# GpSimd's wait ahead of its last two additions of a head pair, and six PSUM banks for the shared units behind the routed slots

## The chip, the cores and the metric

One core of one Trainium2 chip runs the kernel. The metric is the device time of one execution in microseconds (us), as the median of several executions. The engines are named as in the profile: TensorE is PE (PEld its weight loads), VectorE is DVE, ScalarE is ACT, GpSimd is POOL, and SyncE is SP, which here only issues DMAs.

## The reference: what is computed

All is float32. For x of shape (2, 1024, 256) and a context of shape (2, 64, 256):

```
x = x + layer_norm(attention(ctx, layer_norm(x), mask) @ Wo)
x = x + ffn(layer_norm(x))
```

The attention has 8 heads of 64. Queries come from the 1024 rows of x, keys and values from the same rows and, with a mask, from the 64 context rows; q and k are normalised to unit length and scaled, and the softmax takes `q k * 8`. The feed-forward part has one shared unit and sixteen routed ones:

```
shared = (silu(x @ w1) * (x @ w2)) @ w3          # inner size 1024
routed = sum over the 2 best of 16 experts e of
         gate_e * (silu(x @ w1_e) * (x @ w2_e)) @ w3_e   # inner size 256
```

## The kernel before, in words

Each engine has its own program, written out by hand, and semaphores tie them. A `wait_ge(sem, n)` holds everything behind it on that engine.

**Stages.** First come the projections and norms (to some 107 us of the span). Then the attention over eight head pairs (PAIRS = 8; from some 107 to 475 us). Then the output projection, the norms and the routing beside the first shared units. Then the other shared units up to unit 21 (to 618 us), the 47 routed slots (NS = 47; to 755 us), and at last the ten shared units 22 to 31, with the routed results gathered and added meanwhile.

**A head pair.** A pair has 18 score tiles of 128 keys by 512 queries for two heads, handled in six phases of three tiles (`SCORED`). For each tile TensorE makes the scores (line 965) into two banks and adds the negated row maxima by one more pair of matmuls (line 970, with `neg_max`). ScalarE takes the exponential into `prob` (line 1331). TensorE weighs the values with it (lines 985 and 990). Two of the score tiles share one buffer (each is half the partitions), so a pair has 17 held tiles, numbered 0 to 16, and `prob` is a ring of six buffers: ScalarE writes held tile n + 6 over held tile n once it is weighed and added.

**The row sums.** The held tiles are added up per query half into `acc`. GpSimd does most of it, in the order of its queue: held tiles 0 to 5, then for the right half 9 and 10 together (`add_first`, line 715), 8, the left half's `tail` (`add_last`, line 729), 11, 12, 13 and 14 (`add_more`, line 723), and the right half's `tail`. VectorE adds two tiles directly into `tail` (`add_two`, line 1578), once in the middle of a pair (6 and 7) and once at its end (15 and 16). The semaphore `tail_ready` counts VectorE's additions, TAILS = 3 in a pair; `summed` counts GpSimd's. TensorE then sums `acc` over the partitions (`total_pair`, line 1001) in the first phase of the next pair, and GpSimd's first addition of the next pair waits for that.

**VectorE at the end of a pair.** Its queue holds `negate` (line 1561), the `tail` addition (line 1578), and then the next pair's `keep_neg`: it multiplies the transposed maxima, in a bank, with `own_tile` into `neg_max` (line 1569). TensorE transposes the maxima (line 944), turns four query tiles (line 908), makes the scores of the first tile (line 965), and then needs `neg_max` for line 970. After that VectorE makes `q_lo` (line 1539) and the maxima of the next pair (line 1549). The last pair is added up in another way and is not in the loop that the change edits; ahead of its first addition GpSimd adds a bias to `xres` twice (line 704).

**Shared units.** A unit n (32 of them, SU = 8 for each of NG = 4 groups of 512 tokens) has a hidden part, 8 matmuls of 128x512 into a pair of banks (`hidden`, line 1150); a SiLU on ScalarE (line 1416); a product on VectorE that frees the bank pair (line 1702, `hid_ready`); and a down part, 8 matmuls that add into banks 4 and 5 over the eight units of a group (`down`, line 1165). After the last unit of a group VectorE adds banks 4 and 5 to `x2` (`add_shared`, line 1711). BREAK = 22 is the first unit behind the slots and WIDE = 13 the first that rotates over three bank pairs ahead of them. Which pair a unit takes and after which unit a down part comes:

```
        if n < WIDE or n >= BREAK:
            return n % 2
        return (3, WIDE % 2, (WIDE + 1) % 2)[(n - WIDE) % 3]
...
        return (n - 2,) if WIDE < n < BREAK else (n - 1,)
```

A slot uses banks 0 to 3 and, for its result, banks 6 and 7; ScalarE copies the result out and counts `yo_ready` (line 1436).

**Behind the slots.** GpSimd gathers the two routed results of each of 16 token tiles by indirect DMA (line 798, two issues for a tile) into three buffers; the gather of tile n waits for the combine of tile n - 3. VectorE does, unit by unit:

```
        for n in range(BREAK, SU * NG):
            shared_product()
            while done < min(NT, 2 * (n - BREAK) - 1):
                combine(done)
                done += 1
```

`combine` is two operations (line 1894). `shared_product` is the product, and for the first unit of a group it is followed at once by `add_shared` of the group before, which waits for `ysh_made` of that group's last down part. At the end come `add_shared` of the last group and the last store, which ScalarE issues (line 1454).

Of the kernel before, what the change touches and what calls it, by code (L numbers as in the profile page):

```python
# [53 lines left out]
NS = (TOP * NT * P + E * (P - 1)) // P  # L54
# [6 lines left out]
BOTH = TQ  # L61
# [12 lines left out]
LEFT_TAIL, TAILS = 2, 3  # L74


def wait(eng, sem, value):

    if isinstance(value, int) and value <= 0:
        return  # L80
    eng.wait_ge(sem, value)


def build(nc, x, ctx, mask, ln_x_w, ln_x_b, ln_l_w, ln_l_b, wq, wkv, q_scale, k_scale, wo,
# [6 lines left out]
    def sem(name):  # L91
        return es.enter_context(nc.semaphore(name))
# [150 lines left out]
    summed, tail_ready, o_ready = sem("summed"), sem("tail_ready"), sem("o_ready")  # L243
# [20 lines left out]
    rsil_ready, rg_ready, ry_made, yo_ready = sem("rsil_ready"), sem("rg_ready"), sem("ry_made"), sem("yo_ready")  # L264
# [43 lines left out]
    def added(i):  # L308

        return ADDED if i + 1 < PAIRS else LAST_ADDED  # L310

    def probs_to(i, k):

        return 2 * (SLOTS * i + k + (k >= BOTH) + 1)
# [57 lines left out]
    def made_to(u):  # L372

        return sum(k[0] not in ("o", "y") for k in ring_order[:u + 1])
# [61 lines left out]
    BREAK = SU * GB - SU // 4  # L436
    WIDE = COUNT_AT + 3
# [2 lines left out]

    def hidden_pair(n):

        if n < WIDE or n >= BREAK:
            return n % 2
        return (3, WIDE % 2, (WIDE + 1) % 2)[(n - WIDE) % 3]

    def hidden_bank(n, w):

        return bank[2 * hidden_pair(n) + w]

    def down_after(n):

        if n == BREAK - 1:
            return range(n - 2, n + 1)
        if n == SU * NG - 1:
            return range(n - 1, n + 1)
        if n in (0, WIDE, BREAK):
            return ()
        return (n - 2,) if WIDE < n < BREAK else (n - 1,)

    def beside(n):

# [179 lines left out]
    def _(pool):  # L642
# [68 lines left out]
        def add_first(i, c, s):  # L711

            n = HELD * i + s
            pool.wait_ge(probs_ready, probs_to(i, s + 1))
            g.tensor_tensor(acc[:, c, :, :], prob[:, n % PROBS, :, :], prob[:, (n + 1) % PROBS, :, :],  # L715
                            ALU.add).then_inc(summed, 1)

        def add_more(i, c, s, rows=slice(0, P)):

            n = HELD * i + s  # L720
            pool.wait_ge(probs_ready, probs_to(i, s))
            pool.wait_ge(summed, SUMS * i + added(i)[s] - 1)
            g.tensor_tensor(acc[rows, c, :, :], acc[rows, c, :, :], prob[rows, n % PROBS, :, :], ALU.add).then_inc(summed, 1)  # L723

        def add_last(i, c, tails, done):

            pool.wait_ge(tail_ready, TAILS * i + tails)
            pool.wait_ge(summed, SUMS * i + done - 1)
            g.tensor_tensor(acc[:, c, :, :], acc[:, c, :, :], tail[:, :, :], ALU.add).then_inc(summed, 1)

        for i in range(PAIRS - 1):
            if i:
                pool.wait_ge(ring_made, made_to(ring_at[("sums", i - 1)]))
            add_first(i, 0, 0)
            for s in range(2, 6):
                add_more(i, 0, s)
            add_first(i, 1, BOTH + 1)
            add_more(i, 1, BOTH, HIGH)
            add_last(i, 0, LEFT_TAIL, LEFT_SUMMED)
            for s in range(BOTH + 3, BOTH + 7):  # L740
                add_more(i, 1, s)
            add_last(i, 1, TAILS, SUMS)

        pool.wait_ge(c_loaded, 48)
# [59 lines left out]
    def _(pe):  # L804
# [335 lines left out]
        def hidden(g, u):  # L1140
            n = SU * g + u
            if n == WIDE:
                pe.wait_ge(placed, 1)
            elif WIDE < n < BREAK:
                pe.wait_ge(hid_ready, n - 2)
            else:
                wait(pe, hid_ready, n - 1)
            for w in range(2):
                for k in range(DK):
                    last = mm_(hidden_bank(n, w)[:, :], w12s[:, k, w, u * P:(u + 1) * P],  # L1150
                               xfT[:, k, bass.ds(g * GR, GR)], start=(k == 0), stop=(k == DK - 1))
            last.then_inc(hid_made, 1)
# [19 lines left out]
        def shared(n):  # L1172

            g, u = divmod(n, SU)
            if u == 0:
                pe.wait_ge(xf_moved, 2 * g + 2)
            now, last = beside(n), beside(n - 2)
            if last == TQ - 1:
                route()
                turn_logits()  # L1180
            if now is not None and now <= EARLY:
                now = None
            if n == 1:
                pe.wait_ge(y_used, EARLY + 1)
            if n == COUNT_AT:
                count_tokens()
            hidden(g, u)
            if now is not None:
                project_o(now)
            for m in down_after(n):  # L1190
                down(*divmod(m, SU), beside(m) if m < n else None)
# [748 lines left out]
```

## Time and profile before

| what | us |
|---|---|
| median of 3 runs | 813.23 |
| lowest, highest | 812.81, 813.81 |
| the profiled execution's own time | 817.73 |
| its span, first to last instruction | 816.0 |
| TensorE busy (matmuls) | 796.0 (98%) |
| VectorE busy | 500.2 (61%) |
| ScalarE busy | 343.7 (42%) |
| GpSimd busy | 342.4 (42%) |

The mean granted TensorE clock is 0.995 of full speed. Times in the rows are microseconds from the start of the span, durations in groups are nanoseconds where marked so. In a timeline row a start, a duration, the engine, the line, the operation and what it writes and reads are followed by a count when like instructions are merged, and in square brackets by the idle time of the engine before it and what ended that. The ends of matmuls are modelled, and their rows overlap: the start of the next one says more than the end of the last. What lies outside the span of the profiled execution is 817.73 - 816.0 = 1.73 us.

### The profile page before, as it was taken

Reading aid. Unit: us, or ns where it says so; the run is one execution under the profiler, and the core shown is the slowest. Engines: PE = TensorE matmul, PEld = TensorE weight load, DVE = VectorE, ACT = ScalarE, POOL = GpSimd, SP = SyncE. Lnnn points to the kernel's source line nnn. Section 1 sums busy time; section 2 is a strip of 40 time slices with the busy share of each in tenths; the row PEclk is TensorE's granted clock in tenths of the full one; section 3 lists DMA queues with packets and bytes.
Section 4 is the critical chain, followed back from the end, with each engine's and each line's share of the span. In section 5 each row is a group of like instructions: output and inputs, shape, how many; then the busy total and the mean of one; then the engine's idle time right before and its main releaser. Section 6 shows DMA issues by size and latency. Waiting matters only on the chain.

```text
span 816.0 us, 13063 instructions
## 1 busy us (share of the span) xinstructions
PE 796.0 (98%) x4368; PEld 486.3 (60%) x4369; DVE 500.2 (61%) x925; ACT 343.7 (42%) x647; POOL 342.4 (42%) x252
## 2 busy tenths in 40 slices
PE   8999999999999999999999989999999999999987
PEld 4444355554555555455544547756558999999544
DVE  4887867777786878687776845647113333333334
ACT  3555456655655666566555321121112333333110
POOL 2100045868695876858596133203560000000563
PEclk9999999999999999999999999999999999999998
DMA  3105700000101010000020102781522223232343
GB/s 117 40 26 186 234 1 1 2 27 1 29 1 27 1 27 1 8 21 1 27 65 27 27 27 77 227 268 67 181 96 64 92 90 91 90 95 71 94 132 98
DMA packets 52838, 56.27 MB, mean 69 GB/s; under 512 B 9258, under 2 KB 47796, under 8 KB 52788
## 3 DMA queue, kind: packets, MB, share of 16 engines
q1 hardware_dynamic: 49556, 47.10, 18.5%
q0 software_dynamic: 3072, 8.39, 3.1%
q8 instruction: 29, 0.48, 0.3%
q14 instruction: 21, 0.17, 0.1%
q10 hardware_dynamic: 160, 0.14, 0.1%
HBM read 36.86 MB, written 18.67 MB: 68 GB/s over the span
## 4 chain that ended last, share of the span: by engine, by line
PE 88%; issue 6%; DVE 2%; ACT 2%; POOL 1%; DMA 0%; POOLq 0%; ACTq 0%; DVEq 0%
PE bank L1150 13%; PE bank L965 12%; PE bank L990 11%; PE bank L836 11%; PE bank L1215 10%; PE bank L1165 7%; PE bank L924 6%; PE bank L1224 5%; PE bank L970 4%; PE bank L1058 2%; PE bank L908 2%; ACT prob L1331 1%; PE bank L1205 1%; PE bank L985 1%; PE bank L1001 1%
## 5 line engine op out<-in xcount | busy, mean ns | idle before, releaser
L1331 ACT ACTIVATE prob<-bank,zero 128x512 f32<-128x512 f32 x256 | 161.2, 685 | 77.1 <-PE bank L970 74.8
L1549 DVE TENSOR_REDUCE mx<-bank 128x1 f32<-128x512 f32 x256 | 164.3, 686 | 43.4 <-PE bank L924 42.1
L723 POOL TENSOR_TENSOR acc<-acc,prob 128x1024 f32<-128x1024 f32 (+1 forms) x67 | 166.8, 2490 | 9.6
L990 PE MATMUL bank<-prob,vn 128*64 128x512 f32 x512 | 121.1, 602 | 0.0
L1150 PE MATMUL bank<-xfT,w12s 128*128 128x512 f32 x256 | 116.0, 598 | 0.8 <-ACT xfT L1392 0.8
L798 POOL DMA_INDIRECT slot_result<-slot_results,posi x32 | 30.8, 962 | 165.2 <-DMA slot_results<-yo 148.1
L1215 PE MATMUL bank<-xsT,w_slot 128*128 128x128 f32 x752 | 91.9, 275 | 1.0 <-ACT xsT L1426 1.0
L1215 PEld LDWEIGHTS bank<-xsT,w_slot 128*128 128x128 f32 x752 | 89.2, 191 | 6.0 <-ACT xsT L1426 1.6
L715 POOL TENSOR_TENSOR acc<-prob 128x1024 f32<-128x1024 f32 x16 | 41.4, 2587 | 121.5 <-ACT prob L1331 102.4
L1150 PEld LDWEIGHTS bank<-xfT,w12s 128*128 128x128 f32 x256 | 49.1, 193 | 50.8 <-issue 49.2
L1416 ACT ACTIVATE hidden_units<-bank 128x512 f32<-128x512 f32 x32 | 19.0, 597 | 135.4 <-PE bank L1150 123.4
L1165 PE MATMUL bank<-w3s,hidden_units 128*128 128x256 f32 x256 | 62.9, 388 | 5.4 <-DVE hidden_units L1702 5.4
L990 PEld LDWEIGHTS bank<-prob,vn 128*64 128x64 f32 x512 | 32.2, 136 | 58.7 <-issue 41.1
L970 PE MATMUL bank<-neg_max,ones_r 64*128 64x512 f32 x288 | 58.8, 400 | 4.1 <-DVE neg_max L1569 4.0
L924 PE MATMUL bank<-k_hi,q_hi 64*128 64x512 f32 x256 | 61.6, 474 | 1.0 <-DVE mx L1549 0.8
L965 PE MATMUL bank<-q_hi,k_hi 64*128 64x512 f32 x288 | 62.6, 427 | 0.0
L1165 PEld LDWEIGHTS bank<-w3s,hidden_units 128*128 128x128 f32 x256 | 48.8, 194 | 22.9 <-issue 11.0
L1877 DVE TENSOR_TENSOR rgT<-hidden_units,bank 128x256 f32<-128x256 f32 x47 | 19.8, 422 | 68.0 <-ACT hidden_units L1431 68.0
L1702 DVE TENSOR_TENSOR hidden_units<-hidden_units,bank 128x512 f32<-128x512 f32 x32 | 21.9, 687 | 62.3 <-issue 35.2
L965 PE MATMUL bank<-q_hi,k_lo 64*128 64x512 f32 x288 | 57.5, 391 | 0.0
L965 PE MATMUL bank<-q_lo,k_hi 64*128 64x512 f32 x288 | 57.4, 390 | 0.0
L924 PEld LDWEIGHTS bank<-k_hi,q_hi 64*128 64x128 f32 x256 | 24.5, 183 | 52.5 <-DVE mx L1549 25.4
(177 smaller groups left out, 1117.9 us busy)
## 6 DMA issues: line engine op xcount, KB each, us to landing
w12r<-in_L_ffn_routed_w SPq DMA_DIRECT2D x32, 256.0 KB
slot_rows<-zrow SPq DMA_DIRECT2D x47, 128.0 KB, 1.9
xsl<-slot_rows SPq DMA_DIRECT2D x47, 128.0 KB, 2.0
slot_results<-yo SPq DMA_DIRECT2D x47, 128.0 KB, 1.7
w3r<-in_L_ffn_routed_w SPq DMA_DIRECT2D x16, 256.0 KB
rec<-row_sum_reciprocals SPq DMA_DIRECT2D x30, 128.0 KB, 2.9
xin<-in_x SPq DMA_DIRECT2D x16, 128.0 KB, 2.1
w12s<-in_L_ffn_shared_w SPq DMA_DIRECT2D x2, 1024.0 KB, 7.1
```

Of the source, the lines that this page charges most:

```text
L715: g.tensor_tensor(acc[:, c, :, :], prob[:, n % PROBS, :, :], prob[:, (n + 1) % PROBS, :, :], ALU.add).then_inc(summed, 1)
L723: g.tensor_tensor(acc[rows, c, :, :], acc[rows, c, :, :], prob[rows, n % PROBS, :, :], ALU.add).then_inc(summed, 1)
L836: last = mm_(dst[:, :], xT_of(n, c)[:, k, :], wqkv[:, k, j * INNER:(j + 1) * INNER], start=(k == 0), stop=(k == DK - 1))
L924: mm_(two[h][:, :], q_hi[p][rows, t * P:(t + 1) * P], k_hi[p][rows, c * QC:(c + 1) * QC], start=True, stop=True).then_inc(ring_made, 1)
L965: mm_(two[h][:, :], lhs[rows, keys], rhs[rows, queries], start=(lhs is k_hi[p] and rhs is q_hi[p]), stop=False)
L970: mm_(two[h][:, :], ones_r[rows, :], neg_max[rows, queries], start=False, stop=True) .then_inc(scores_made, 1)
L990: last = mm_(o_bank(i, c)[rows, :], vn[:, kt, b, (2 * j + h) * DH:(2 * j + h + 1) * DH], prob[:, n % PROBS, h, :], start=(s == 0), stop=(s ...
L1150: last = mm_(hidden_bank(n, w)[:, :], w12s[:, k, w, u * P:(u + 1) * P], xfT[:, k, bass.ds(g * GR, GR)], start=(k == 0), stop=(k == DK - 1))
L1165: last = mm_(bank[4 + j // 2][:, (j % 2) * D:(j % 2 + 1) * D], hbuf[:, u % 4, j * P:(j + 1) * P], w3s[:, u, :], start=(u == 0 and j % 2 == ...
L1215: last = mm_(bank[2 + p][:, j * P:(j + 1) * P], w_slot[:, p, k, j * P:(j + 1) * P], xsT[:, p, k, :], start=(k == 0), stop=(k == DK - 1))
L1331: a(prob[rows, held % PROBS, h, :], bank[2 * (n % 2) + h][rows, :], ACT.Exp, bias=bias[rows, :])\
L1549: v.tensor_reduce(mx[:, h, t, c:c + 1], ring_bank(u)[:, :], AX.X, ALU.max).then_inc(ring_used, 1)
```

## The change

GpSimd's loop over the first seven pairs waits for all three of VectorE's `tail` additions of the pair ahead of held tile 13 (BOTH + 5); before, it waited for the third one ahead of its last addition only. Behind the slots, units 22 to 31 rotate over three pairs of banks (0 and 1, 2 and 3, 6 and 7) in place of two; a down part comes two units after its hidden part, three of them come after unit 31, and unit 24 first waits until the last slot result has been copied out of banks 6 and 7.

```
     def hidden_pair(n):
 
-        if n < WIDE or n >= BREAK:
+        if n >= BREAK:
+            return (0, 1, 3)[(n - BREAK) % 3]
+        if n < WIDE:
             return n % 2
         return (3, WIDE % 2, (WIDE + 1) % 2)[(n - WIDE) % 3]
 
@@ down_after(n)
         if n == BREAK - 1:
             return range(n - 2, n + 1)
         if n == SU * NG - 1:
-            return range(n - 1, n + 1)
-        if n in (0, WIDE, BREAK):
-            return ()
-        return (n - 2,) if WIDE < n < BREAK else (n - 1,)
+            return range(n - 2, n + 1)
+        if n in (0, WIDE, WIDE + 1, BREAK, BREAK + 1):
+            return {WIDE + 1: (n - 2,)}.get(n, ())
+        return (n - 2,) if n > WIDE else (n - 1,)
 
@@ GpSimd, for i in range(PAIRS - 1)
             add_last(i, 0, LEFT_TAIL, LEFT_SUMMED)
-            for s in range(BOTH + 3, BOTH + 7):
-                add_more(i, 1, s)
+            add_more(i, 1, BOTH + 3)
+            add_more(i, 1, BOTH + 4)
+            pool.wait_ge(tail_ready, TAILS * (i + 1))
+            add_more(i, 1, BOTH + 5)
+            add_more(i, 1, BOTH + 6)
             add_last(i, 1, TAILS, SUMS)
 
@@ TensorE, hidden(g, u)
             if n == WIDE:
                 pe.wait_ge(placed, 1)
-            elif WIDE < n < BREAK:
+            elif n > WIDE and n != BREAK:
                 pe.wait_ge(hid_ready, n - 2)
             else:
                 wait(pe, hid_ready, n - 1)
+            if n == BREAK + 2:
+                pe.wait_ge(yo_ready, NS)
```

## Rows read from the trace of the kernel before

**Rows 1.** Windows: one pair's stretch; busy us per engine (instructions), clock, DMA share, GB/s

```profile
319.50:364.30 44.80, 44.13 (x297) 22.98 (x295) 35.09 (x54) 27.24 (x45) 32.55 (x14) 1.00 0.05 13
```

**Rows 2.** Waits of TensorE: us in total, times, longest

```profile
PE bank L970 <- DVE neg_max L1569: 4.0, 6, 0.7
```

**Rows 3.** Timeline at the end of the fifth pair, all engines

```profile
327.09 2.91 DVE L1578 TENSOR_TENSOR tail<-prob 128x1024 f32<-128x1024 f32 x1 [0.65 <-ACT prob L1331]
...
329.03 0.50 PE L965 MATMUL bank<-q_hi,k_hi 64*128 64x512 f32 x2
...
329.92 0.68 DVE L1569 TENSOR_TENSOR neg_max<-bank,own_tile 128x512 fp32r<-128x512 f32 x1
...
330.65 0.50 PE L970 MATMUL bank<-neg_max,ones_r 64*128 64x512 f32 x2 [0.67 <-DVE neg_max L1569]
...
333.90 1.27 ACT L1331 ACTIVATE prob<-bank,zero 128x512 f32<-128x512 f32 x2 [0.21 <-PE bank L970]
...
336.67 1.06 PE L1001 MATMUL bank<-acc,ones_r 128*32 128x512 f32 x8
```

**Rows 4.** Timeline in the middle of the same pair, all engines

```profile
305.48 1.21 DVE L1578 TENSOR_TENSOR tail<-prob 128x1024 f32<-128x1024 f32 x1
...
307.50 0.69 DVE L1569 TENSOR_TENSOR neg_max<-bank,own_tile 128x512 fp32r<-128x512 f32 x1 [0.81 <-PE bank L944]
307.83 0.50 PE L965 MATMUL bank<-q_hi,k_hi 64*128 64x512 f32 x2
...
308.62 0.41 PE L970 MATMUL bank<-neg_max,ones_r 64*128 64x512 f32 x2
```

**Rows 5.** Timeline of GpSimd at the end of the fifth pair: held tiles 13, 14, tail

```profile
326.55 2.36 POOL L723 TENSOR_TENSOR acc<-acc,prob 128x1024 f32<-128x1024 f32 x1
...
329.06 3.19 POOL L723 TENSOR_TENSOR acc<-acc,prob 128x1024 f32<-128x1024 f32 x1
...
332.39 2.39 POOL L729 TENSOR_TENSOR acc<-acc,tail 128x1024 f32<-128x1024 f32 x1
```

**Rows 6.** Chain that ended last, behind the slots: start, us, what

```profile
769.10 3.43 PE bank L1150 x8
772.53 1.73 PE bank L1165 x8
...
789.74 4.68 PE bank L1150 x8
...
795.78 0.04 issue
795.82 2.44 PE bank L1165 x8
798.26 4.68 PE bank L1150 x8
```

**Rows 7.** Timeline of VectorE behind the slots

```profile
769.14 1.29 DVE L1711 TENSOR_TENSOR x<-bank,x 128x512 f32<-128x512 f32 x2 [0.41 <-issue]
770.52 2.00 DVE L1894 SCALAR_TENSOR_TENSOR x<-slot_result,gate,x 128x256 f32<-128x256 f32 x4
...
776.10 1.04 DVE L1894 SCALAR_TENSOR_TENSOR x<-slot_result,gate,x 128x256 f32<-128x256 f32 x2 [1.25 <-DMA slot_result<-slot_results,posi]
```

**Rows 8.** Timeline of GpSimd behind the slots: first issues of tiles 4 and 11

```profile
771.83 0.95 POOL L798 DMA_INDIRECT slot_result<-slot_results,posi  x1 [3.05 <-DVE x L1894]
...
789.54 0.94 POOL L798 DMA_INDIRECT slot_result<-slot_results,posi  x1 [0.30 <-issue]
```

**Rows 9.** Timeline of TensorE at the end of the first pair

```profile
150.28 0.49 PE L965 MATMUL bank<-q_hi,k_hi 64*128 64x512 f32 x2
...
151.38 0.49 PE L970 MATMUL bank<-neg_max,ones_r 64*128 64x512 f32 x2
```

**Rows 10.** Timeline of GpSimd at the start of the last pair

```profile
427.56 2.39 POOL L715 TENSOR_TENSOR acc<-prob 128x1024 f32<-128x1024 f32 x1 [0.63 <-PE bank L1001]
```

**Rows 11.** Timeline of VectorE: the last addition

```profile
811.59 0.69 DVE L1711 TENSOR_TENSOR x<-bank,x 128x512 f32<-128x512 f32 x1 [0.17 <-PE bank L1165]
```

## The prediction

> **What bounds the kernel now.** I read the share of each engine in stretches first, then who waits for whom, then the timeline at the two places that the change touches, then the chain that ended last.
>
> In one head pair's stretch TensorE is busy 44.13 us of 44.80, VectorE 35.09 and GpSimd 32.55 [rows 1]. So TensorE sets the pace, and an edit on GpSimd is worth only what TensorE waits for. The list of waits holds six of the neg_max matmul (line 970) for VectorE's neg_max, 4.0 us in total, none over 0.7 [rows 2]; the chain that ended last has one more place, a halt behind the slots.
>
> The first belongs to the end of a pair. VectorE's tail addition (line 1578) starts at 327.09 and takes 2.91 us; neg_max follows it, so TensorE, whose scores of the next pair began at 329.03, starts the neg_max matmul only at 330.65, 1.62 us later [rows 3]. In the middle of the same pair the same addition takes 1.21, neg_max starts 0.33 ahead of the scores, and the matmul comes 0.79 after them [rows 4]. What differs is GpSimd: at the pair's end it is inside an addition of its own from 326.55 to 328.91, and the next one, beside which VectorE's runs, takes 3.19 in place of 2.4 [rows 5]. VectorE's excess of 1.70 is about the rest of GpSimd's addition (328.91 - 327.09 = 1.82): the two additions exclude each other.
>
> The halt, in the shared units behind the slots, is not a property of that stage. Elsewhere in it the chain is matmuls alone, 3.43 us for a unit's hidden part and 1.73 for its down part. From 789.74 on it has 4.68, a halt until 795.82, 2.44 and 4.68 up to 802.94 [rows 6]. Undisturbed, 3.43 + 1.73 + 3.43 would have ended at 798.33. The halt and the slower clock after it cost 4.61 us. This profiled execution took 817.73 us, the median is 813.23: a difference of 4.5. I take it that the executions timed have no such halt, and work with 817.73 - 4.61 = 813.1 for the profile, 813.2 for the median.
>
> **The change, part by part.**
>
> *GpSimd's wait ahead of held tile 13* (seven pair ends). It removes no work. GpSimd ends held tile 12 at 326.55 less the gap, before VectorE starts at 327.09 [rows 3, 5], so VectorE finds it idle: 1.21, end at 328.30. neg_max then hangs on its transpose, at 329.03 - 0.33 = 328.70, and ends at 329.39; the matmul needs it at 329.03 + 0.79 = 329.82 [rows 3, 4]. TensorE gains 330.65 - 329.82 = 0.83.
> What is queued behind the wait: tiles 13 and 14, the tail's addition, then the next pair's first, and for them wait the exponentials that reuse the buffers and the sums (line 1001). GpSimd restarts at 328.30 plus a handover; the rows bound it by 0.04 (VectorE to TensorE, [rows 6]) and 0.3 (a combine, from 770.52 on and 1.04 long, to the gather issue at 771.83, [rows 7, 8]); I take 0.10, nearer the plain one. Three additions, 2.51 from start to start and 2.39 for the last [rows 5]: 328.40 + 5.02 + 2.39 = 335.8. The sums started at 336.67 and would now like to at 335.84 [rows 3]: met by a hair, so I count 0.82 per end. The exponential of the next pair's tile 2, at 333.90 now, wants tile 13's addition, done by 330.8; covered by over 2 us. The queues of SP and the DMAs follow the sums and shift with them.
> First pair end: the matmul comes 151.38 - 150.28 = 1.10 after the scores [rows 9]: 1.10 - 0.79 = 0.31. Sum: 6 x 0.82 + 0.31 = **-5.2 us**. Bounds: the waits alone, 6 x 0.67 + 0.15, say 4.2 (4.0 of it in [rows 2]); at most 0.93 each if the exponentials behind the matmul catch up as well, 5.9.
> By the Trainium skill, Perfetto Trace Analysis, Optimization Strategy, one looks for the gaps between slices on the engine that is optimized; by gaps the sum is 4.2 and the forecast one us higher. I keep the start-to-start difference, since the ends of matmuls are modelled.
>
> At the last of these ends two additions to xres stand in GpSimd's queue ahead of the last pair's first addition, which then waits 0.63 for the sums [rows 10]. The tail's addition ends 335.8 - 334.8 = 1.0 later [rows 5], the sums come 0.8 earlier: GpSimd enters the last pair 1.0 + 0.8 - 0.6 = 1.2 us late against TensorE. Nothing waits for these additions at once: the exponentials reuse the first buffer only six tiles on, by the order of the code. Counted as nothing; if the cover is gone, up to 1.2.
>
> *Six banks behind the slots.* Nothing is computed less. Hidden units of 22 on rotate over three bank pairs, a down part comes two units after its hidden part instead of one. TensorE has no waits there without the halt [rows 6], so the deeper lag buys nothing: 0. The new wait for the last slot result is met: hidden parts 22 and 23, 6.9 us, lie before it.
> What the lag moves: the last down part of group 2 (unit 23) now comes behind hidden 24 and hidden 25, one hidden part (3.43) later. VectorE's order is written out: product 24, then the two additions of group 2 (line 1711), then the combines. They stand at 769.14 and 770.52 now [rows 7], so they go to 772.57 and 773.95. Queued behind: combines 1 and 2, product 25 (not needed by TensorE before its down part, covered), and for combine 1 waits GpSimd's gather of tile 4, which started at 771.83 [rows 8]: now 775.26. From there GpSimd issues without a break: seven tiles from 771.83 to 789.54, 2.53 each [rows 8]. Gather 15 starts at 775.26 + 11 x 2.53 = 803.1. Gather 4 began at 771.83 and its combine at 776.10 [rows 7, 8]: 4.27 to landing. Combine 15 at 807.4, 1.04 long; then 0.1 and the two last additions, 1.29 [rows 7]: 809.8. The kernel before, without the halt, ended its last addition at 811.59 + 0.69 - 4.61 = 807.7 [rows 11]. So **+2.1 us**. Bounds: 0, if the gathers have as much slack as they lose; 3.43, if all of the delay reaches the end.
>
> Sum: 813.2 - 5.2 + 2.1 = **810.1**.
>
> **Rivals.**
> 1. *The gathers' delay is hidden.* For: the last combine stands behind product 31 in VectorE's order now, so the gathers had some slack. Against: I count that slack at 1.3, and 3.43 is lost. Time 813.2 - 5.2 = 808.0. Chance 0.12.
> 2. *GpSimd becomes the bound of the pair's end* (ends on the slower side). Place: the sums. If only one of the three moved additions takes 3.19 again [rows 5], they end at 336.6 and the sums come no earlier than now: part one gives 0, part two stays, 815.3. It decides from the point where the three take over 8.2 us in place of 7.4; if all take 3.19, the sums come 1.6 late seven times, 826.7. For: TensorE and GpSimd are due at the same tenth. Against: neg_max ran its usual 0.68 beside the 3.19 [rows 3], so VectorE's later work holds nobody. Chance 0.08, a share of it for a wait that changes nothing, as GpSimd is idle soon enough by only 0.7 us.
> The Trainium skill, SBUF — State Buffer, Who interferes with whom, has it that a VectorE instruction with two SBUF inputs excludes a GpSimd one that reads SBUF, for the whole instruction, and that one with a single SBUF input does not; neg_max and the maxima read a bank, so by that rule the three additions run free, as the 0.68 has it.
> 3. *A smaller gain.* Handover and additions cost 0.15 more per end, and the gathers' delay reaches the end whole: 813.2 - 4.2 + 3.4 = 812.4. Chance 0.10.
> 4. *The halt is in every execution*, and the lag of two units (two hidden and two down parts, about 10 us less silu and product) covers it: 813.2 - 5.2 + 2.1 - 4.6 = 805.5. Against: 817.73 next to 813.23. Chance 0.04.
>
> **The numbers.** My forecast has 0.66; its own range is 808.6 to 811.8 (part one 4.2 to 5.9, part two 1.3 to 2.8). With rival 1 whole and most of rival 3 the range is 807.7 to 812.5. What a measurement can tell from no change is 0.2%, 1.6 us: faster is below 811.6, slower above 814.8. Faster 0.82 (forecast, rivals 1 and 4), same 0.10 (rival 3), slower 0.08 (rival 2).
>
> **What the profile after would show.** Fifteen tail additions of 1.21 and none over 1.3; no wait of line 970 over 0.2; GpSimd idle for some 2 us ahead of held tile 13, then three additions of 2.4; sums every 44.0 us in place of 44.8. Behind the slots: VectorE idle for over 5 us ahead of line 1711; gather 4 later by 3.4 us, counted from the first gather; an end that hangs on a gather, not on a down matmul. Wrong would be: sums that wait for GpSimd by more than 0.1 us, additions of 2.6 or more behind the wait, or last additions that follow the last down part at once.

## The result

The changed kernel takes 809.95 us in the median of 22 runs (808.64 to 813.73), the kernel before in the same rounds 812.67 (811.05 to 814.20, 22 runs). The ratio is 0.9969, 95% interval 0.9961 to 0.9977: 2.7 us less in the median. The forecast was 810.1, a gain of 3.1 from a median that stood at 813.2 then. Of all runs told of here one, 824.07 us of the kernel before, is in a slower state of the chip, and the ratios leave it out.

### The profile page after: what moved, and what is told of

The parts are those of the page before. It is cut to its first block, busy times and chain, and to the rows that moved or that the text cites. A ratio compares the mean times of both kernels' runs of the same rounds, so it can differ in the third digit from the quotient of the medians.

```text
span 809.1 us, 13063 instructions
## 1 busy us (share of the span) xinstructions
PE 792.4 (98%) x4368; PEld 484.5 (60%) x4369; DVE 487.6 (60%) x925; ACT 343.3 (42%) x647; POOL 336.9 (42%) x252
## 3 DMA queue, kind: packets, MB, share of 16 engines
q1 hardware_dynamic: 49556, 47.10, 18.8%
## 4 chain that ended last, share of the span: by engine, by line
PE 77%; POOL 10%; issue 6%; DVE 3%; ACT 2%; DMA 1%; POOLq 1%; DVEq 0%; ACTq 0%
PE bank L970 11%; PE bank L1222 10%; PE bank L1157 10%; PE bank L841 10%; PE bank L995 9%; PE bank L1172 5%; PE bank L929 5%; PE bank L1231 5%; POOL acc L725 4%; PE bank L975 3%; POOL acc L731 2%; POOL slot_result L803 2%; PE bank L1063 2%; PE bank L913 2%; ACT prob L1338 1%
## 5 line engine op out<-in xcount | busy, mean ns | idle before, releaser
L725 POOL TENSOR_TENSOR acc<-acc,prob 128x1024 f32<-128x1024 f32 (+1 forms) x67 | 162.3, 2422 | 23.2 <-DVE tail L1585 14.6
L841 PE MATMUL bank<-wqkv,xT 128*128 128x512 f32 x112 | 50.4, 596 | 0.9 <-ACT xT L1266 0.5
```

What stands on the lines that cost most here:

```text
L841: last = mm_(dst[:, :], xT_of(n, c)[:, k, :], wqkv[:, k, j * INNER:(j + 1) * INNER], start=(k == 0), stop=(k == DK - 1))
```

## The profile after

The profiled execution took 810.81 us, its span is 809.1. The page's first part, which answers to the table of before:

```profile
span 809.1 us, 13063 instructions
...
PE 792.4 (98%) x4368; PEld 484.5 (60%) x4369; DVE 487.6 (60%) x925; ACT 343.3 (42%) x647; POOL 336.9 (42%) x252
```

VectorE is busy 12.6 us less than before with the same 925 instructions, and GpSimd 5.5 less: no work was removed, so what each spends less is time in which an instruction of its own is held up. The line numbers have moved: line 965 of before (the scores) is 970 now, 970 is 975, 1001 is 1006, 1578 is 1585, 1569 is 1576, 723 is 725, 729 is 731, 1711 is 1718, 1894 is 1901 and 798 is 803.

The end of the fifth pair, on all engines (timeline, answers to [rows 3]):

```profile
325.15 1.22 DVE L1585 TENSOR_TENSOR tail<-prob 128x1024 f32<-128x1024 f32 x1 [0.69 <-ACT prob L1338]
...
326.76 0.69 DVE L1576 TENSOR_TENSOR neg_max<-bank,own_tile 128x512 fp32r<-128x512 f32 x1 [0.38 <-PE bank L949]
327.08 0.50 PE L970 MATMUL bank<-q_hi,k_hi 64*128 64x512 f32 x2
...
327.89 0.40 PE L975 MATMUL bank<-neg_max,ones_r 64*128 64x512 f32 x2
...
334.03 1.06 PE L1006 MATMUL bank<-acc,ones_r 128*32 128x512 f32 x8
```

The tail addition takes 1.22 in place of 2.91; neg_max now waits for its transpose (line 949) and not for VectorE's own queue; the neg_max matmul starts 0.81 after the scores, where it was 1.62. The sums start at 334.03.

GpSimd at the same place (timeline, answers to [rows 5]): held tiles 13 and 14, and the tail.

```profile
326.45 2.39 POOL L725 TENSOR_TENSOR acc<-acc,prob 128x1024 f32<-128x1024 f32 x1 [2.02 <-DVE tail L1585]
...
328.98 2.40 POOL L725 TENSOR_TENSOR acc<-acc,prob 128x1024 f32<-128x1024 f32 x1
...
331.53 2.36 POOL L731 TENSOR_TENSOR acc<-acc,tail 128x1024 f32<-128x1024 f32 x1
```

It is idle for 2.02 us, starts 0.08 after the tail addition, and ends at 333.89. TensorE's sums follow 0.14 later, and in place of the wait for neg_max [rows 2] the list has a short one for GpSimd, at four of the seven ends:

```profile
PE bank L1006 <- POOL acc L731: 0.6, 4, 0.2
```

From sums to sums it is 44.14 us now (157.44 at the end of the first pair, 422.31 at that of the seventh), 44.83 before (157.41 to 426.39).

Behind the slots, VectorE (timeline, answers to [rows 7, 11]):

```profile
762.27 0.69 DVE L1709 TENSOR_TENSOR hidden_units<-hidden_units,bank 128x512 f32<-128x512 f32 x1 [1.17 <-ACT hidden_units L1423]
768.53 1.29 DVE L1718 TENSOR_TENSOR x<-bank,x 128x512 f32<-128x512 f32 x2 [5.57 <-PE bank L1172]
769.91 2.00 DVE L1901 SCALAR_TENSOR_TENSOR x<-slot_result,gate,x 128x256 f32<-128x256 f32 x4
...
802.75 1.05 DVE L1901 SCALAR_TENSOR_TENSOR x<-slot_result,gate,x 128x256 f32<-128x256 f32 x2 [0.78 <-DMA slot_result<-slot_results,posi]
803.89 1.29 DVE L1718 TENSOR_TENSOR x<-bank,x 128x512 f32<-128x512 f32 x2
```

and GpSimd, the first issues of gathers 4 and 15 (answers to [rows 8]):

```profile
771.23 0.94 POOL L803 DMA_INDIRECT slot_result<-slot_results,posi  x1 [5.43 <-DVE x L1901]
...
798.79 0.95 POOL L803 DMA_INDIRECT slot_result<-slot_results,posi  x1 [0.30 <-issue]
```

VectorE stands 5.57 us ahead of the two additions of group 2, with combines 1 and 2 behind them; GpSimd therefore stands 5.43 us ahead of gather 4. From there it never stops, and the last combine waits for gather 15. The chain that ended last runs through it, where it ran through down matmuls before [rows 6]:

```profile
798.79 0.95 POOL slot_result L803
799.74 0.30 issue
800.04 2.69 DMA slot_result<-slot_results,posi
802.73 0.03 issue
802.75 0.48 DVE x L1901
```

From the first hidden part of unit 22 (751.14) to the end of the last addition it is 54.04 us. Before it was 755.19 to 812.28, 57.09, with the halt, and 52.48 when its 4.61 are taken off.

## The experiments

Seven kernels ran on two chips, four more on a third. The times of a kernel are compared with runs of the kernel before on the same chip. The ratios are not those of the two medians (for the wait alone these would give 0.9953, not 0.9973); where the two disagree, or the scatter hides a difference, the interval and the profiles decide.

**The wait alone.** The kernel before, with this edit and no other:

```
-            for s in range(BOTH + 3, BOTH + 7):
-                add_more(i, 1, s)
+            add_more(i, 1, BOTH + 3)
+            add_more(i, 1, BOTH + 4)
+            pool.wait_ge(tail_ready, TAILS * (i + 1))
+            add_more(i, 1, BOTH + 5)
+            add_more(i, 1, BOTH + 6)
```

> The kernel before with GpSimd's wait ahead of held tile 13 alone. My theory (GpSimd's and VectorE's additions exclude each other; the bank part only delays the gathers): the changed kernel lost 1.6 us behind the slots, from the first hidden part to the last addition 54.04 us in place of 52.48 without the halt, so this one is faster than before by 4.0 to 4.3 us (ratio 0.995), faster than the changed kernel by 1.5, every tail addition takes 1.2, the sums come every 44.14 us. Rival (the two parts need each other, as the deeper lag hides something of the first): no faster than the changed kernel, 2.7 us off.

Median 812.12 (808.47 to 818.70, 12 runs) against 815.95 (811.07 to 824.07, 35 runs), 3.8 us less; ratio 0.9973, interval 0.9941 to 1.0004, too wide to tell it from no change, or from the 2.7 us of the changed kernel. The profile has the sums every 44.16 us, tail additions of 1.22, and 52.49 us behind the slots. So the first part gives the same here as in the changed kernel, and the stage behind the slots is 1.55 us shorter. That this stage takes 52.49 without a halt was only an inference until here.

**The banks alone.** The changed kernel with the loop of before on GpSimd.

> The changed kernel with GpSimd's wait taken back. My theory: slower than before by 1.6 us (ratio 1.002), pair ends every 44.8 us as before, the stage behind the slots as in the changed kernel: VectorE's two additions of group 2 wait over 5 us, and gather 4 starts about 6 us after the end of gather 3. Rival (the lag buys something in runs where ScalarE or VectorE is late): the same as before or faster by up to 1.

Median 816.71, ratio 1.003 (1.000 to 1.0061): on the slower side, as expected, but the interval reaches no change. The profile shows it: sums every 44.83 us, and 54.02 behind the slots. VectorE's row there:

```profile
770.41 1.29 DVE L1715 TENSOR_TENSOR x<-bank,x 128x512 f32<-128x512 f32 x2 [5.57 <-PE bank L1169]
```

The same 5.57: this delay belongs to the second part alone. In the profiles the two parts add up, and neither needs the other.

**The combines first.** The changed kernel, with VectorE's order changed at unit 24:

```
             if n == SU * GB:
                 product(GB, 0)
...
             while done < min(NT, 2 * (n - BREAK) - 1):
                 combine(done)
                 done += 1
             if n == SU * GB:
                 v.drain()
                 add_shared(GB - 1)
```

> The changed kernel, but VectorE makes combines 1 and 2 ahead of the two additions of group 2. My theory (the loss is the gather of tile 4 behind that wait): gather 4 starts right behind gather 3, the last addition waits for the last down part, and the kernel is faster than the changed one by 1.5 us, as fast as the wait alone (4.1 off the kernel before). Rival (the loss comes of the three down parts in a row at the end, with the last product just ahead of them): no better than the changed kernel.

Median 810.17, ratio 0.9946 (0.9921 to 0.9971), as against 0.9973 (0.9941 to 1.0004) for the wait alone: not told apart by the times. Gather 4 follows gather 3 at once, with no wait for a combine:

```profile
766.99 0.95 POOL L803 DMA_INDIRECT slot_result<-slot_results,posi  x1 [0.30 <-issue]
768.24 0.95 POOL L803 DMA_INDIRECT slot_result<-slot_results,posi  x1 [0.30 <-issue]
```

VectorE's additions of group 2 still come late (3.07 idle ahead of them), the three down parts still stand in a row at the end, and the stage takes 52.49. So the 1.55 us were the gathers behind that wait, and not the row of down parts.

**Three bank pairs, no lag.** The changed kernel with `down_after` of before.

> The changed kernel with three bank pairs behind the slots but each down part one unit after its hidden part, as before. My theory: the banks alone cost and bring nothing, the loss is the order of the down parts, so 4.1 us faster than before, like the wait alone. Rival (the bank pair 6 and 7, or its wait for the last slot result, costs): as slow as the changed kernel or slower.

Median 810.46, ratio 0.9959 (0.9935 to 0.9983); 52.49 behind the slots, as with two bank pairs. The banks cost and bring nothing; the lag does the harm.

Its profile, though, spans 810.7 us, 4 more than the wait alone, and so does not fit. Two stretches from sums to sums hold the difference. One that is short and one that is long (windows; busy us per engine, then clock, DMA share, GB/s):

```profile
245.35:289.46 44.11, 43.97 (x295) 23.05 (x296) 33.44 (x53) 27.24 (x45) 31.78 (x13) 1.00 0.05 13
289.46:335.44 45.98, 44.07 (x295) 23.08 (x296) 35.49 (x53) 27.25 (x45) 31.49 (x13) 1.00 0.05 13
```

VectorE is busy 2.05 us more in the long one. The timeline in the middle of that pair:

```profile
310.70 2.36 POOL L717 TENSOR_TENSOR acc<-prob 128x1024 f32<-128x1024 f32 x1 [7.58 <-ACT prob L1338]
310.73 2.88 DVE L1613 TENSOR_TENSOR on<-o_raw,rec 128x512 f32<-128x512 f32 x1
...
314.58 0.49 PE L929 MATMUL bank<-k_hi,q_hi 64*128 64x512 f32 x2 [1.75 <-DVE k_lo L1546]
```

and the same place in the profile of the wait alone:

```profile
310.25 0.68 DVE L1609 TENSOR_TENSOR on<-o_raw,rec 128x512 f32<-128x512 f32 x1
310.26 2.91 POOL L715 TENSOR_TENSOR acc<-prob 128x1024 f32<-128x1024 f32 x1 [7.61 <-ACT prob L1334]
```

VectorE's division by the row sums (line 1606 of before) and GpSimd's first addition of the right half (line 715) start within 0.03 us of each other. In one outcome the division takes its 0.68 and GpSimd 2.91 in place of 2.4, which costs next to nothing. In the other GpSimd takes 2.36, the division 2.88 in place of 0.68, k_lo is late, and TensorE waits 1.75 us. It looks like the exclusion of the pair's end over again, as a race that either can win, and VectorE loses here. The recorded starts don't quite tell who wins: where VectorE lost, GpSimd stands 0.02 or 0.03 ahead, but in the wait alone it stands 0.02 ahead at 221.95 and VectorE won. The profile of the wait alone has no pair lost, that of the combines first has two, this one two, and the one without the additions of tiles 13 and 14 (below) has one; in those of the kernel before and of the changed one all six divisions take 0.68.

**The wait one addition later,** ahead of held tile 14, bank part left out.

> The kernel before with GpSimd's wait ahead of held tile 14 in place of 13 (one addition later), bank part left out. My theory (VectorE's tail addition waits for the end of the GpSimd addition that is under way): tile 13's addition is under way when VectorE wants to start, so the tail addition still takes 2.9 us and neg_max is as late as before: the same as before within 0.5 us (GpSimd then adds tile 14 in 2.4 in place of 3.2 but later, so nothing is won or lost). Rival (it is the addition that starts after VectorE's, tile 14's, that slows it): the tail addition takes 1.2 to 1.5 and the kernel gains 3 us or more.

Median 812.56 against 812.67, ratio 1.0012 (0.9985 to 1.0040). The tail addition still takes 2.87 to 2.95 at six of the seven ends. The rows at the fifth:

```profile
326.41 2.89 DVE L1581 TENSOR_TENSOR tail<-prob 128x1024 f32<-128x1024 f32 x1 [0.66 <-ACT prob L1334]
...
329.38 2.39 POOL L723 TENSOR_TENSOR acc<-acc,prob 128x1024 f32<-128x1024 f32 x1 [1.16 <-DVE tail L1581]
```

Tile 14's addition is now alone and takes 2.39, and the tail addition takes 2.89 beside tile 13's. So what VectorE waits for is the addition under way when it wants to start, tile 13's.

**The wait one addition earlier,** ahead of held tile 12, bank part left out.

> The kernel before with GpSimd's wait ahead of held tile 12 (one addition earlier than the change has it), bank part left out. My theory (the sums are the next bound; with three additions behind the wait they are met within 0.15 us): four additions lie behind it, so the sums come 2.5 us later than with the wait at 13 at each of seven ends, the kernel is slower than before by 7 x (2.5 - 0.65) = 13 us (ratio 1.016), tail additions 1.2. Rival (something else holds the sums, the additions have slack): the gain of 4 us stays.

Median 833.38 against 812.67, ratio 1.0259 (1.0242 to 1.0276). The direction is as expected and the size is not: 20.7 us in place of 13. The sums do wait for GpSimd, as long as expected:

```profile
PE bank L1004 <- POOL acc L729: 18.5, 7, 2.6
```

but a pair's stretch shows a second cost, a clock below full speed:

```profile
350.44:398.30 47.86, 45.23 (x297) 24.32 (x298) 32.23 (x53) 27.16 (x44) 31.71 (x13) 0.96 0.04 12
```

Shorter windows put it just behind the wait that ended at 350.44 (the granted clock is the third number from the end):

```profile
352.00:354.00 2.00, 2.00 (x12) 1.54 (x10) 1.29 (x2) 0.27 (x2) 1.98 (x1) 0.50 0.01 1
354.00:356.00 2.00, 2.00 (x16) 1.65 (x14) 1.45 (x3) 1.47 (x3) 1.88 (x1) 0.73 0.06 10
356.00:358.00 2.00, 2.00 (x16) 1.03 (x14) 1.29 (x3) 2.00 (x4) 1.86 (x2) 1.00 0.01 1
```

The granted clock is at its lower level, 1.2 GHz, for some 3 us, and TensorE is busy 45.2 us a pair in place of 44.0. Seven times 1.2 is some 8 us; with the 13 expected that comes to about the 20.7 measured. That the clock is all of the rest is worked out so, not measured apart.

**Without the two additions.** The kernel before; of tiles 13 and 14 only one column each is added, so the kernel leaves nearly all of them out of the row sums and its result is not the reference's.

> The kernel before with the additions of held tiles 13 and 14 cut to one column each in seven pairs, so the row sums leave those two tiles out; no wait is added, the bank part is left out. It shows the pair end with neither the exclusion nor GpSimd as the next bound. My theory: tail additions 1.2, no wait of TensorE for neg_max or for the sums, 44.0 us from sums to sums in place of 44.14 with the wait, so 1.0 us faster than the wait alone (5.1 off the kernel before). Rival (the gain per end is 0.68 for another reason than GpSimd's lateness, as an exponential that comes as late): the same as the wait alone, 44.14 between the sums.

Median 806.56, 6.1 us less; ratio 0.9937 (0.9907 to 0.9967). Where no race is lost, it is 43.91 to 43.95 us from sums to sums (one stretch has 45.75). So without GpSimd as the next bound a pair's end gains 0.90 us, with it 0.69.

**The order fixed.** The kernel before with the wait ahead of tile 13, and:

```
+            if i:
+                pool.wait_ge(o_ready, 2 * i - 1)
             add_first(i, 1, BOTH + 1)
```

> The kernel before with GpSimd's wait ahead of held tile 13 and one more: in pairs 1 to 6 GpSimd's first addition of the right half (held tiles 9 and 10) waits for VectorE's division by the row sums (line 1606), which starts within 0.02 us of it. In three profiles so far GpSimd came first at one or two of six pairs, the division took 2.9 in place of 0.68, and that pair 1.85 us longer. My theory (the start that is first decides, and this scatters the executions): with the order fixed no division is long, the executions lie within 1 us, and the median is 808.5, the lowest times of the wait alone, on whatever chip. Rival (the scatter of the executions is something else): as wide as before, 808 to 818.

Median 807.64 (806.85 to 809.12, 5 runs) against 812.46 (810.52 to 816.86, 16 runs); ratio 0.9940, interval 0.9926 to 0.9953. Its rows in the middle of the fifth pair:

```profile
311.19 0.68 DVE L1611 TENSOR_TENSOR on<-o_raw,rec 128x512 f32<-128x512 f32 x1
311.79 0.99 DVE L1544 SCALAR_TENSOR_TENSOR k_lo<-bank,qks,k_hi 128x512 fp32r<-128x512 f32 x2
311.94 2.38 POOL L715 TENSOR_TENSOR acc<-prob 128x1024 f32<-128x1024 f32 x1 [8.34 <-DVE on L1611]
```

All six divisions take 0.68, and GpSimd's addition 2.38. The median is below the 808.5 expected; the runs lie within 2.3 us, not within 1. So the race was part of the scatter at most.

**The changed kernel with the order fixed.**

> The changed kernel with the same order fixed. My theory: 1.6 us slower than the wait with the order (the gathers' delay, now without the scatter), 810.1. Rival (the bank part costs nothing in the median): within 0.5 us of it.

Median 809.69 (809.19 to 811.43), ratio 0.9965 (0.9951 to 0.9979): 2.05 above the one before in the median, for 1.6 expected; the slowest of its runs with the wait and the order took 809.12, the fastest here 809.19. Behind the slots it is 54.07 against 52.49. The bank part's cost stands without the race as well.

**The order fixed and nothing else.**

> The kernel before with the same order fixed and no other edit. My theory: the lowest times of the kernel before, 811.5 to 812.5, without its scatter; 4.0 to 4.3 us slower than the wait with the order. Rival (the wait ahead of tile 13 mostly shifts the race, not the pair's end): the difference is below 2 us.

Median 813.80 (812.45 to 816.33, 11 runs), ratio 1.0018 (1.0008 to 1.0029), 6.2 above the wait with the order. I had this wrong: it is slower than the kernel before. GpSimd starts its half of the pair 0.76 after the division in place of with it, is later at the pair's end, and the tail addition waits longer, 3.10 in place of 2.91 (here the fifth pair's):

```profile
327.35 3.10 DVE L1580 TENSOR_TENSOR tail<-prob 128x1024 f32<-128x1024 f32 x1 [0.46 <-ACT prob L1333]
```

Sums come every 45.06 us. The runs still scatter over 3.9 us, so the race is not all of the scatter.

**The division always last.** The kernel before; in pairs 1 to 6 VectorE waits for GpSimd's addition first:

```
+                        if i and more:
+                            dve.wait_ge(summed, SUMS * i + 6)
                         if i:
                             divide(2 * i - 2)
```

> The kernel before with the race always lost: in pairs 1 to 6 VectorE's division waits until GpSimd's addition of held tiles 9 and 10 is done. My theory: six times 1.9 to 2.0 us, 11 to 12 us slower than the lowest times of before, about 823 to 824, with little scatter; this is what the longest of the executions so far (824.07) came near to. Rival (the late division is hidden and the 1.85 us had another cause): below 3 us slower.

Median 831.25, ratio 1.0227 (1.0211 to 1.0242), 18.8 us slower than before, 7 more than expected. The waits of TensorE:

```profile
PE bank L924 <- DVE k_lo L1539: 11.6, 6, 1.9
PE bank L924 <- DVE mx L1549: 4.2, 4, 1.2
PE bank L970 <- DVE neg_max L1569: 3.0, 3, 1.0
```

The late k_lo costs the six times 1.9 that I had worked out, so a division behind GpSimd's addition is what a lost race costs. What I had not are waits for VectorE's maxima behind it, and, as in the run with the wait ahead of tile 12, a granted clock of 0.96 in three of the six stretches from sums to sums: these take 48.40 to 48.49 us, the three at full clock 47.18 to 47.20.

## Why the prediction was right, step by step, and where it missed

- **GpSimd's wait frees the tail addition: right.** It takes 1.22 or 1.23 at all seven ends; before it took 2.39 at the first and 2.87 to 2.94 at the others. What holds it up is tile 13's addition, as the wait shifted behind that one shows.
- **The gain of 0.83 for TensorE at an end, were nothing else in the way: a little low.** Without tiles 13 and 14 it is 0.90, nearer to the upper bound of 0.93. Whether the exponentials make the difference is not shown.
- **"Met by a hair", 0.82 per end: the term that was mis-sized.** It measured 0.69. The three additions end where they were put (7.44 us after their start, 7.41 in the sum, the handover from VectorE 0.08 for 0.10), but the sum had no handover from GpSimd to TensorE, and that is 0.14. That is more than the 0.1 which the prediction itself named as a sign of being wrong. GpSimd is the bound of the pair's end, which was rival 2, though it takes 0.13 of the gain where the rival had all of it gone; the first half of rival 3, 0.15 more at each end, came nearest. Six times 0.69 and 0.2 for the first end make 4.3 for a predicted 5.2. The Trainium skill (Perfetto Trace Analysis, Optimization Strategy) has one find the gaps on the engine in question; their sum here, 4.2, is nearer. But it is nearer because of GpSimd's lateness, since without that an end gains 0.90, more than its gap of 0.67. The Trainium skill (SBUF — State Buffer, Who interferes with whom) has it that a VectorE instruction with at most one SBUF input, outside its 2-port modes, does not contend with GpSimd. This trace agrees: the three additions take 2.36 to 2.40 at the fifth pair's end beside neg_max, q_lo and the maxima.
- **The last pair entered late: nothing, as counted.** From the seventh sums to the last ones it is 21.35 us, 21.30 before.
- **The deeper lag buys nothing, and moves group 2's additions by one hidden part: right.** Gather 4 starts 20.09 us after the first hidden part; 16.64 before; 3.45 more for a predicted 3.43.
- **The delay at the end, +2.1: mis-sized, it is 1.55.** The gathers keep a pace of 2.505 us (771.23 to 798.79, eleven of them), not 2.53: 0.3. The last lands 3.96 after its first issue, not 4.27: 0.3. I had taken one row for a figure that varies from gather to gather.
- **The halt is not in the executions timed.** 817.73 - 4.61 = 813.1 was the right base by the medians (813.23, 812.67), and the stage takes 52.49 in all eight profiles of kernels with the old order of down parts. Why it came in that one execution, I can't say. No run could call it up, so whether the deeper lag would cover it was not tried.

The two errors, 0.9 and 0.5, have opposite signs and cancel in part: 2.7 measured (4.3 less 1.6), 3.1 predicted. That the median itself, 809.95, lies only 0.15 from the forecast is luck beyond that: the kernel before came out at 812.67, 0.56 below the base of the sum.

Not foreseen at all was the race in the middle of the pairs. In the three profiles that show it, each pair that loses it is 1.8 to 1.9 us longer. How often each kernel loses it in the executions timed is not shown. No pair of 18 lost it in the three profiles in which the tail additions are still late and no order is fixed (before, the banks alone, the wait ahead of tile 14), four of 24 did in those with the wait ahead of tile 13 (changed, wait alone, combines first, no lag). So it may take a little of the gain, though 4.3 less 1.6, read from profiles without a loss, agrees with the medians.

## What to carry to other kernels

Where two engines exclude each other for whole instructions, look at which is under way when the other, on which TensorE depends, becomes ready, and hold back the one with slack; then add up what now lies behind the wait, handovers of 0.1 us at both ends included, as it may be the next bound. Where two such instructions start at a tie, a wait can fix their order, if the held engine has slack behind it: with the first part it went into the fastest version here that still computes the reference, 4.8 us faster than before (0.9940, the changed kernel 0.9969); in the kernel before the same wait cost 1.3 us.

A deeper lag between two stages moves every consumer that stands in an ordered queue. Check what a third engine has waiting behind the moved one; here two combines put in front of the two additions brought all of it back.

## What the runs showed of the hardware that I had not expected

- Where VectorE and GpSimd start within 0.03 us of each other, 2.2 us of VectorE's time (0.68 or 2.88) and 1.75 of TensorE's hang on who gets ahead, while GpSimd loses only 0.5 when it is the one held up. The Trainium skill (SBUF — State Buffer, Who interferes with whom) says that issue order decides who blocks; the runs with the order fixed either way agree (0.68 in all six pairs, and TensorE's waits of 1.9 in all six). What was new is that a kernel can have such a tie in every pair, and fall to either side from one pair to the next.
- A wait of TensorE for GpSimd of 2.6 us, once in 48, is followed by some 3 us at 1.2 GHz: all six stretches of the run with the wait ahead of tile 12 show a mean of 0.96. The waits of 0.7 us at neg_max were not followed by it, the clock is 1.00 there [rows 1], nor was the one of 1.75 us in the long stretch of the run without the lag (1.00).
- Once in thirteen profiles, that of the kernel before, ScalarE's SiLU of a unit started at 794.45, although the unit's last matmul starts at 787.42 in the trace, with VectorE idle behind it. The cause stays open.

```profile
794.45 1.08 ACT L1416 ACTIVATE hidden_units<-bank 128x512 f32<-128x512 f32 x2 [10.96 <-PE bank L1150]
```
